# A decoder layer with routed experts on one core: scores over 128 rows, context turned by layout, and a new order at the seams

## The chip, the cores and the metric

One core of one Trainium2 chip. The metric is the device time of one execution in microseconds (us). Engines are named as the profile names them: PE is TensorE, PEld its weight loads, DVE VectorE, ACT ScalarE, POOL GpSimd, SP SyncE, which here issues DMAs only. A line number (L1232) is a line of the kernel before.

## The reference, cut to what matters

16 batches of 128 tokens of width 128, in 32-bit floats: self-attention with 16 heads of 64 and rotary positions, cross-attention to a context of 128 rows, a layer of 8 experts of which each token takes two, and a norm after each of the three.

```
for each batch b of 16:
    xn      = layernorm(x) * gamma + beta
    q, k, v = split(xn @ w_qkv)                       # 16 heads of 64
    q, k    = rotate(q), rotate(k)
    x1 = layernorm(x + softmax(q k^T / 8) v @ w_out + b_out)     # per head
    x2 = layernorm(x1 + softmax(causal(x1 ctx^T) / sqrt(128)) ctx)
    logits = (x2 @ gate_w + gate_b) / 0.9             # 8 experts
    two largest -> softmax over them
    y   = sum over the two of p * (gelu(x2 @ w1[e] + b1[e]) @ w2[e] + b2[e])
    out = layernorm(x2 + layernorm(y) * g + b)
```

## The kernel before

**Stages.** The five engines run streams written out by hand, kept together by semaphores. The batch stage is a loop of turns, b = -3 to 18 (`turns`), each with four slots. In turn b the scores and exponentials of batch b run beside the values and output projection of batch b-1, the cross-attention of b-2 and b-3, and the projections of b+1. The order inside a turn is fixed by `iteration(t)` of every engine. After batch 15 there are turns without scores, into which the first twelve of 46 expert tiles are put (`EARLY`, called by `drain(b, slot)`). Then tiles 12 to 45 run alone, and a tail mixes and normalises the last sets.

**Scores.** The rotated queries and keys are transposed on PE (`transpose_rot`, L1206; c = 0 and 2 are queries, 1 and 3 keys), four pairs of heads at a time, and ACT copies them into rotT with one copy of 128x512 (`rotT_copy`, L548). Each 128-row column block holds a pair of heads, 64 rows each. `scores` (L1226 to L1234) multiplies the 64 rows of one head: the quad t takes four pairs, all of them on the same side t % 2. Each matmul of 32-bit floats shows as two in the trace, so that a quad is 8. ACT then makes the exponentials with their sums (L531), POOL divides (L672), PE transposes the probabilities (L1240), ACT copies them, and PE multiplies with the values (L1252).

**Context.** SP loads the context of a batch (L411 to L415) into one of two buffers, after the cross product that read that buffer before. PE transposes it (L1220) beside x1 (L1219) and the centred x (L1223) in `turn_three`, ACT copies x1 and the context together (L563, 128x256), makes xn (L569, twice), and the dots (L1372) multiply the two. The cross product (L1356) reads the context as loaded.

**Tiles.** POOL scatters the tokens of a batch into slots by expert (L657). SP's `load(u)` reads the tile's row and expert from memory, then issues the loads of the tokens (L426) and of the first weights (L428); it waits for the scatters ahead of tile 0 and of the second group's first tile (u = 22). PE transposes a tile (`turn_tile`, L1286), multiplies (`hidden` L1296, `expert_out` L1308) with ACT's gelu between them (L497); DVE adds the bias (L952) and POOL sends the rows out (`send`, L697). In the loop over tiles ACT and DVE mix the first four sets of two batches at tiles set by MIX_AT: `gate_first` (ACT, L623) reads a pair of expert outputs, which SP loads with `pair` (L439) behind the loads of tile PAIRS_AFTER = 37 and the following ones; `mix` (DVE, L1085), `centre` (L1093), `add_residual` (L1106) and `last_norm` (L1117) follow one tile each. DVE's `gate_pair(1)` waits for an exponential of POOL (L649).

**Tail.** Sets 4 to 7 come after the last tile. POOL takes the roots of all norms (`root`, L257, with pow) and, for the last three sets, the last norm (L689). SP stores the sets in order (L447).

**Copies of the last turns.** ACT copies the transposed x2 (L596) behind the tile of slot 2, and PE's transposes of the cross probabilities (L1421) and the router (L1264) wait for it. DVE copies the logits (`logits_copy`, L824) one turn after the router, and PE's next cross product (L1356) waits for that copy.

## Time and profile before

| | before |
|---|---|
| median of 3 runs | 451.4 us (451.18 to 451.74) |
| the profiled execution | 453.11 us |
| its span | 451.3 us |
| mean granted clock of TensorE, of full speed | 0.954 |
| busy: PE, DVE, ACT, POOL | 390.5, 301.4, 298.2, 300.3 us |

The span runs from the first to the last instruction of one profiled execution; the time includes what lies around it. The windows view gives, for a stretch, the busy time of each engine, the granted TensorE clock as a share of full speed, and what the DMA engines did. The timeline lists instructions with their start and length, neighbours of one kind in one line, and in brackets the idle time of the engine before it and what ended it. A group of instructions shows count, busy time, mean length in ns, and the idle time ahead of them. The batch stage reaches to about 300 us, the tiles to about 420, the tail from there.

### The profile page before, as it was taken

The numbers are of one execution on the slowest core, as the hardware profiler recorded it, in microseconds if no ns is written. First come the engines' busy times: TensorE is split into PE (matmuls) and PEld (weight loads), VectorE is DVE, ScalarE is ACT, GpSimd is POOL, SyncE is SP. The second block draws the span as 40 slices with busy tenths as digits, with TensorE's granted clock in tenths as the row PEclk, the third lists the DMA queues.
The fourth block names the chain that finished last, engine by engine and source line by source line (L and its number), as shares of the span: only waits on it lengthen the run. The fifth ranks groups of instructions, "written<-read, shape, count | busy, mean of one in ns | idle before, by whom it ended". The sixth has DMA issues, their size and how long they took to land.

```text
span 451.3 us, 10694 instructions
## 1 busy us (share of the span) xinstructions
PE 390.5 (87%) x3073; PEld 342.3 (76%) x3073; DVE 301.4 (67%) x1012; ACT 298.2 (66%) x1060; POOL 300.3 (67%) x386
## 2 busy tenths in 40 slices
PE   3899999999999999999999999957778997999100
PEld 1678888888888888888878887746778997999100
DVE  5676787897887888976889788651242342368780
ACT  5487767777767778687776876854675675788110
POOL 3886675676677666769897787570445577667543
PEclk9999999999999999999999999995998999999755
DMA  7999200000000000000000000016344765796301
GB/s 246 322 407 354 60 1 8 7 1 8 7 2 6 3 7 7 4 12 26 15 26 6 20 21 12 20 53 182 107 141 123 200 191 159 220 285 191 98 31 35
DMA packets 31708, 40.88 MB, mean 91 GB/s; under 512 B 4130, under 2 KB 20548, under 8 KB 31652
## 3 DMA queue, kind: packets, MB, share of 16 engines
q1 hardware_dynamic: 28960, 34.87, 25.6%
q0 software_dynamic: 2496, 5.25, 3.3%
q8 instruction: 27, 0.44, 0.4%
q14 instruction: 29, 0.24, 0.2%
q10 hardware_dynamic: 196, 0.08, 0.1%
HBM read 24.84 MB, written 15.34 MB: 89 GB/s over the span
## 4 chain that ended last, share of the span: by engine, by line
PE 68%; DVE 8%; ACT 6%; POOL 6%; issue 5%; DMA 3%; SPq 1%; ACTq 1%; POOLq 0%; DVEq 0%
PE ps L1232 13%; PE ps L1240 7%; PE ps L1296 7%; PE ps L1252 6%; PE ps L1308 6%; PE ps L1396 6%; PE ps L1206 5%; PE ps L1183 4%; PE ps L1185 4%; PE ps L1184 4%; ACT probs L531 3%; PE ps L1356 1%; PE ps L1286 1%; POOL x_slots L657 1%; DVE sums L860 1%
## 5 line engine op out<-in xcount | busy, mean ns | idle before, releaser
L531 ACT ACTIVATE probs<-ps,negmax 128x128 f32<-128x128 f32 x256 | 90.8, 380 | 5.9 <-DVE negmax L804 5.8
L1232 PE MATMUL ps<-rotT 64*128 64x128 f32 x512 | 73.9, 285 | 0.6 <-ACT rotT L548 0.5
L497 ACT ACTIVATE g_sb<-ps,vec_cols 128x128 f32<-128x128 f32 x184 | 57.5, 365 | 23.8 <-PE ps L1296 23.4
L1232 PEld LDWEIGHTS ps<-rotT 64*128 64x128 f32 x512 | 61.7, 187 | 13.6 <-issue 6.8
L697 POOL DMA_INDIRECT y_tokens<-y_out,y_to x46 | 45.3, 985 | 40.0 <-DVE y_out L952 36.3
L538 ACT ACTIVATE probsT<-ps 128x512 f32<-128x512 f32 x64 | 38.3, 599 | 48.5 <-PE ps L1240 48.5
L672 POOL TENSOR_TENSOR probs<-probs,rden 128x512 f32<-128x512 f32 x64 | 66.7, 1042 | 1.7 <-DVE rden L809 1.4
L667 POOL TENSOR_TENSOR rot<-rope_cos,rope_sin 128x256 f32<-128x256 f32 x64 | 46.5, 726 | 19.8 <-DVE rope_sin L799 19.3
L1296 PE MATMUL ps<-xT,w_in 128*128 128x128 f32 x368 | 58.6, 284 | 0.7 <-ACT g_sb L497 0.7
L1308 PE MATMUL ps<-w_sb,g_sb 128*128 x368 | 57.0, 279 | 2.5 <-DVE y_out L952 2.5
L531 ACT ACTIVATION_READ_ACCUMULATOR probs<-ps,negmax 128x1 f32 x256 | 56.3, 220 | 0.0
L1308 PEld LDWEIGHTS ps<-w_sb,g_sb 128*128 128x128 f32 x368 | 49.5, 196 | 2.9 <-issue 2.9
L1296 PEld LDWEIGHTS ps<-xT,w_in 128*128 128x128 f32 x368 | 50.6, 200 | 0.9 <-issue 0.9
L257 POOL TENSOR_TENSOR norm_rstd<-norm_veps,half 128x1 f32<-128x1 f32 (+1 forms) x40 | 23.5, 587 | 41.0 <-DVE norm_veps L251 41.0
L804 DVE TENSOR_REDUCE negmax<-ps 128x4 f32<-128x512 f32 x64 | 43.7, 683 | 9.3 <-PE ps L1232 9.3
L1183 PE MATMUL ps<-wqkv_hi,xn_hi 128*128 128x512 f32 x96 | 44.6, 465 | 2.6 <-POOL xn_lo L729 1.5
L668 POOL TENSOR_TENSOR rot<-rope_cos,rope_sin 128x256 f32<-128x256 f32 x64 | 46.8, 731 | 0.0
L799 DVE TENSOR_TENSOR rope_cos<-ps,ropes 128x512 f32<-128x512 f32 x64 | 43.4, 678 | 4.3 <-PE ps L1185 4.1
L951 DVE TENSOR_TENSOR y_to<-x_in,routes 128x1 uint32<-128x1 f32 x46 | 8.7, 189 | 53.4 <-PE ps L1308 49.1
L799 DVE TENSOR_TENSOR rope_sin<-ps,ropes 128x512 f32<-128x512 f32 x64 | 43.4, 679 | 0.0
L1240 PE MATMUL ps<-ident,probs 128*128 128x128 f32 x256 | 42.4, 289 | 0.6 <-POOL probs L672 0.6
L548 ACT ACTIVATE rotT<-ps 128x512 f32<-128x512 f32 x64 | 38.0, 594 | 6.3 <-PE ps L1206 6.3
(131 smaller groups left out, 835.3 us busy)
## 6 DMA issues: line engine op xcount, KB each, us to landing
w_in<-in_L_ffn_w_dram SPq DMA_DIRECT2D x46, 256.0 KB, 2.9
x_slots<-zeros SPq DMA_DIRECT2D x8, 680.0 KB, 8.8
x_slots<-zeros SPq DMA_DIRECT2D x8, 408.0 KB, 8.2
x_in<-x_slots SPq DMA_DIRECT2D x46, 68.0 KB
y_pair<-y_tokens SPq DMA_DIRECT2D x8, 256.0 KB, 3.8
w_sb<-in_L_attn_w_qkv_dram SPq DMA_DIRECT2D x6, 256.0 KB, 4.6
ctx_in<-in_ctx_dram SPq DMA_DIRECT2D x16, 64.0 KB, 1.8
out_dram<-y_pair SPq DMA_DIRECT2D x8, 128.0 KB
```

The source lines that it names most:

```text
L497: ins = act.activation(g_sb[:, u % 2, f, :], h_ps[which][:, j * SLOTS:(j + 1) * SLOTS], ACT.Gelu, bias=vec_cols[:, bass.ds(e * FT + (2 + f ...
L531: e = act.activation(probs[:, t, h, :], score_ps[t % 2][:, h * N:(h + 1) * N], ACT.Exp, bias=negmax[:, t, h:h + 1], accum_out=den[:, t, h: ...
L667: pool.tensor_tensor(o[:, :, 0, :], co[:, :, 0, :], si[:, :, 1, :], ALU.add)
L668: pool.tensor_tensor(o[:, :, 1, :], co[:, :, 1, :], si[:, :, 0, :], ALU.add).then_inc(s_rot, 1)
L672: pool.tensor_tensor(probs[:, t, :, :], probs[:, t, :, :], rden[:, t, :].unsqueeze(2).to_broadcast([128, 4, N]), ALU.mult).then_inc(s_prob ...
L697: pool.indirect_dma_start(out=y_tokens, out_offset=bass.IndirectOffsetOnAxis(ap=y_to[:, n, :], axis=0), in_=y_out[:, n, :], in_offset=None ...
L799: ins = dve.tensor_tensor(dst[:, c % 2, :].rearrange("p (h j) -> p h j", j=HD), p, table, ALU.mult)
L1183: pe.matmul(proj_ps[c % 2], xn_hi[:, r, :], wqkv_hi[:, c, :], start=True, stop=False)
L1232: ins = pe.matmul(score_ps[t % 2][:, j * N:(j + 1) * N], rotT[rows_, r, 0, pair, :], rotT[rows_, r, 1, pair, :], start=True, stop=True)
L1240: ins = pe.transpose(probsT_ps[:, j * N:(j + 1) * N], probs[:, t, j, :], ident[:, :])
L1296: ins = pe.matmul(h_ps[which][:, j * SLOTS:(j + 1) * SLOTS], w1_in[:, n, f * 128:(f + 1) * 128], xT[:, u % 3, :], start=True, stop=True)
L1308: ins = pe.matmul(oe_ps[u % 2], g_sb[:, u % 2, f, :], w2_sb[:, bass.ds(e * F + f * D, D)], start=(f == 0), stop=(f == FT - 1))
```

## The change

1. Scores: the queries go into qT, which has two copies of each pair, in each of which the 64 rows of the other head are zero; the keys go into kT. A matmul now runs over all 128 rows. Each query copy of ACT becomes two of 64 rows. POOL clears the zero halves with two memsets ahead of all its other work.
2. Context: the host gives the context transposed as a further input. SP loads both forms, the transpose on PE goes, and ACT copies x1T alone. The dots wait for the load.
3. SP: the load of the last context stands behind the first four tile loads.
4. The x2T copy stands ahead of the tile of slot 2. DVE copies the logits of the last batches in the router's own turn.
5. The second `gate_pair` moves from tile 20 to tile 26, and each mix one tile ahead.
6. Tail: ACT takes the roots of sets 4 to 7 and DVE their reciprocals and last norms; DVE mixes and centres set by set.

The diff, cut to its core:

```diff
+            def deviation(self, act, n, k, at):
+
+                act.wait_ge(self.s_veps, n)
+                act.activation(self.veps[:, at:at + k], self.veps[:, at:at + k], ACT.Sqrt).then_inc(self.s_dev, 1)
+
+            def invert(self, dve, n, k, at):
+
+                dve.wait_ge(self.s_dev, n)
+                dve.reciprocal(self.rstd[:, at:at + k], self.veps[:, at:at + k]).then_inc(self.s_rstd, 1)
...
+            def load_ctx(n):
+                after(sp, s_cross, n - 1)
+                sp.dma_start(ctx_in[:, n % 2, :], ctx_kv[n]).then_inc(s_ctx[n % 2], 16)
+                sp.dma_start(ctxT_in[:, n % 2, :], ctx_t[n]).then_inc(s_ctx[n % 2], 16)
...
-                if t.has(-1):
-                    r = t.ring(-1)
-
-                    after(sp, s_cross, b - 2)
-                    sp.dma_start(ctx_in[:, r, :], ctx_kv[b - 1]).then_inc(s_ctx[r], 16)
+                if t.has(-1) and b < B:
+                    load_ctx(b - 1)
...
             for u in range(LEAD):
                 load(u)
+            load_ctx(B - 1)
...
             def rotT_copy(b, r, c):
                 act.wait_ge(s_rotT, 4 * b + c + 1)
-                act.activation(rotT[:, r, c % 2, 4 * (c // 2):4 * (c // 2) + 4, :],
-                               turn_ps.rearrange("p (a b) -> p a b", a=4), ACT.Copy).then_inc(s_rotT_sb, 1)
+                turned = turn_ps.rearrange("p (a b) -> p a b", a=4)
+                four = slice(4 * (c // 2), 4 * (c // 2) + 4)
+                if c % 2:
+                    act.activation(kT[:, r, four, :], turned, ACT.Copy).then_inc(s_rotT_sb, 1)
+                else:
+                    act.activation(qT[0:HD, r, 0, four, :], turned[0:HD], ACT.Copy)
+                    act.activation(qT[HD:128, r, 1, four, :], turned[HD:128], ACT.Copy).then_inc(s_rotT_sb, 1)
...
                 if t.has(-2):
-                    act.activation(x1ctxT[:, :, :].rearrange("p a b -> p (a b)"), turn_ps[:, 0:2 * N],
-                                   ACT.Copy).then_inc(s_x1ctxT_sb, 1)
+                    act.activation(x1T[:, :], turn_ps[:, 0:N], ACT.Copy).then_inc(s_x1T_sb, 1)
...
-                drain(b, 2)
                 if t.has(-3):
                     act.wait_ge(s_x2T, b - 2)
                     act.activation(x2T[:, t.ring(-3), :], turn_ps[:, 0:N], ACT.Copy).then_inc(s_x2T_sb, 1)
+                drain(b, 2)
...
-            for k in range(len(MIX_AT), len(SETS)):
+            act.activation(table[:, :], euler[:, :], ACT.Sqrt)
+            gate_first(FIRST_SETS - 1)
+            norm_f.deviation(act, FIRST_SETS, WIDE, (FIRST_SETS - 1) % Z_RING * WIDE)
+            norm_3.deviation(act, FIRST_SETS, WIDE, (FIRST_SETS - 1) % Z_RING * WIDE)
+            for k in range(FIRST_SETS, len(SETS)):
                 gate_first(k)
+            for norm in (norm_f, norm_3):
+                for k in range(FIRST_SETS, len(SETS)):
+                    norm.deviation(act, k + 1, WIDE, k % Z_RING * WIDE)
...
         def _(pool):
+            pool.memset(qT[HD:128, :, 0, :, :], 0.0)
+            pool.memset(qT[0:HD, :, 1, :, :], 0.0).then_inc(s_blank, 1)
+            pool.wait_ge(s_blank, 1)
             pool.wait_ge(s_half, 1)
...
-            k = FIRST_SETS - 1
-            norm_f.root(pool, k + 1, WIDE, k % Z_RING * WIDE)
-            norm_3.root(pool, k + 1, WIDE, k % Z_RING * WIDE)
-            for k in range(FIRST_SETS, len(SETS)):
-                norm_f.root(pool, k + 1, WIDE, k % Z_RING * WIDE)
-            for k in range(FIRST_SETS, len(SETS)):
-                norm_3.root(pool, k + 1, WIDE, k % Z_RING * WIDE)
-                last_norm(k)
...
-                if t.has(-4):
+                if t.has(-4) and b <= B:
                     logits_copy(b - 4)
...
+                if b >= B:
+                    logits_copy(b - 3)
                 drain(b, 3)
...
-                    logits_copy(B - 1)
...
-                if u == LATE + 8:
+                if u == LATE + 14:
                     gate_pair(1)
...
             k = FIRST_SETS - 1
             mix(k)
             centre(k)
+            invert(norm_f, k)
             add_residual(k)
+            invert(norm_3, k)
             last_norm(k)
             for k in range(FIRST_SETS, len(SETS)):
                 mix(k)
-            for k in range(FIRST_SETS, len(SETS)):
                 centre(k)
             for k in range(FIRST_SETS, len(SETS)):
+                invert(norm_f, k)
                 add_residual(k)
+            for k in range(FIRST_SETS, len(SETS)):
+                invert(norm_3, k)
+                last_norm(k)
...
-                    pe.transpose(turn_ps[:, 0:N], x1[:, t.ring(-2), :], ident[:, :])
-                    ins = pe.transpose(turn_ps[:, N:2 * N], ctx_in[:, t.ring(-2), :], ident[:, :])
+                    ins = pe.transpose(turn_ps[:, 0:N], x1[:, t.ring(-2), :], ident[:, :])
...
+                if b == 0 and t == 0:
+                    pe.wait_ge(s_blank, 1)
                 for j in range(4):
                     pair, side = head_of(t, j)
-                    rows_ = slice(HD * side, HD * side + HD)
-                    ins = pe.matmul(score_ps[t % 2][:, j * N:(j + 1) * N], rotT[rows_, r, 0, pair, :],
-                                    rotT[rows_, r, 1, pair, :], start=True, stop=True)
+                    ins = pe.matmul(score_ps[t % 2][:, j * N:(j + 1) * N], qT[:, r, side, pair, :], kT[:, r, pair, :],
+                                    start=True, stop=True)
...
-                    pe.matmul(small_ps, x1ctxT[:, 0, :], x1ctxT[:, 1, :], start=True, stop=True).then_inc(s_dots, 1)
+                    pe.wait_ge(s_ctx[t.ring(-2)], 32 * (b // 2))
+                    pe.matmul(small_ps, x1T[:, :], ctxT_in[:, t.ring(-2), :], start=True, stop=True).then_inc(s_dots, 1)
...
-MIX_AT = {0: 33, 1: 36, 2: 39, 3: 42}
+MIX_AT = {0: 32, 1: 35, 2: 38, 3: 41}
```

## Rows read from the trace of the kernel before

**Rows 1.** Windows: length, busy (count) of PE, PEld, DVE, ACT, POOL, PEclk, DMA, GB/s

```profile
60.20:202.12 141.92, 141.81 (x1133) 122.19 (x1133) 117.56 (x347) 105.49 (x398) 97.10 (x137) 1.00 0.02 6
...
202.12:221.00 18.88, 18.88 (x155) 16.55 (x155) 13.74 (x46) 15.19 (x60) 17.62 (x23) 1.00 0.06 20
...
303.75:313.98 10.23, 7.22 (x40) 6.59 (x41) 0.81 (x4) 4.09 (x10) 1.12 (x2) 0.50 0.71 187
337.87:341.28 3.41, 3.41 (x16) 3.37 (x17) 0.00 (x0) 1.18 (x4) 1.28 (x2) 0.50 0.15 46
```

**Rows 2.** Timeline of PE in turn 5: start, length, engine, line, operation

```profile
158.74 0.27 PE L1220 MATMUL ps<-ident,ctx_in 128*128 128x128 f32 x1
158.85 0.27 PE L1223 MATMUL ps<-ident,xc 128*128 128x128 f32 x1
159.05 1.16 PE L1232 MATMUL ps<-rotT 64*128 64x128 f32 x8
160.14 0.66 PE L1240 MATMUL ps<-ident,probs 128*128 128x128 f32 x4
160.63 0.60 PE L1206 MATMUL ps<-ident,rot 128*128 128x128 f32 x4
```

**Rows 3.** Timeline of ACT, the same part of that turn

```profile
157.28 0.59 ACT L548 ACTIVATE rotT<-ps 128x512 f32<-128x512 f32 x1
157.76 0.37 ACT L531 ACTIVATE probs<-ps,negmax 128x128 f32<-128x128 f32 x1
...
159.78 0.46 ACT L569 ACTIVATE xn_hi<-ps,vec_cols 128x128 fp32r<-128x128 f32 x1
```

**Rows 4.** Chain of waits of the first 8 us (first line); groups of instructions (others)

```profile
2.02 3.85 DMA vec_rows<-in_L_ffn_b_dram
...
L672 POOL TENSOR_TENSOR probs<-probs,rden 128x512 f32<-128x512 f32 x64 | 66.7, 1042 | 1.7 <-DVE rden L809 1.4
...
L788 DVE MEMSET zeros<- 128x1360 f32 x1 | 1.2, 1192 | 0.3 <-issue 0.3
```

**Rows 5.** Timelines of SP and POOL; DMA issues; tile x_slots, who waited (us, times)

```profile
300.00 0.33 SPq L415 DMA_DIRECT2D ctx_in<-in_ctx_dram  x1
301.49 0.35 SPq L426 DMA_DIRECT2D x_in<-x_slots  x1
...
294.71 0.96 POOL L657 DMA_INDIRECT x_slots<-x_all,rows  x1 [0.30 <-issue]
...
x_slots<-x_all,rows POOLq DMA_INDIRECT x32, 2.4
...
  PE ps L1286: 5.2, 2
```

**Rows 6.** Groups of instructions L1356 and L1421; timeline of PE near 337 us

```profile
L1356 PE MATMUL ps<-ctx_in,cprobsT 128*128 128x128 f32 x32 | 7.0, 300 | 3.0 <-DVE logits L824 2.8
...
L1421 PE MATMUL ps<-ident,cprobs 128*128 128x128 f32 x16 | 4.4, 276 | 3.2 <-ACT x2T L596 3.2
...
337.56 0.30 PE L1421 MATMUL ps<-ident,cprobs 128*128 128x128 f32 x1 [2.42 <-ACT x2T L596]
```

**Rows 7.** Timelines of PE, SP and ACT in the tiles

```profile
377.03 0.71 PE L1308 MATMUL ps<-w_sb,g_sb 128*128 x4 [2.50 <-DVE y_out L952]
...
394.62 0.38 SPq L439 DMA_DIRECT2D y_pair<-y_tokens  x1
...
397.79 0.69 ACT L623 ACTIVATE z<-y_pair,pair_g 128x128 f32<-128x128 f32 x2
```

**Rows 8.** Timeline of the tail; groups of instructions; operations of the closing line L100

```profile
439.92 5.09 SPq L447 DMA_DIRECT2D out_dram<-y_pair  x3
...
440.23 0.17 DVE L251 TENSOR_SCALAR norm_veps<-norm_mv 128x2 f32<-128x2 f32 x1
...
L689 POOL TENSOR_SCALAR y_pair<-z,norm_mv,norm_rstd 128x128 f32<-128x128 f32 x6 | 4.8, 812 | 0.3
...
L100 POOLq DRAIN  x1: 8093/8093/8093, 443.0 to 443.0; - x1
```

More of the change, by code:

```diff
@@ L153, in decoder_kernel @@
         hold = sb("hold", [128, 1])
+        table = sb("table", [128, 1])
         zeros = sb("zeros", [128, max(FULL) * W])
@@ L170, in decoder_kernel @@
         rot = sb("rot", [128, 2, CHUNK])
-        rotT = sb("rotT", [128, 2, 2, PAIRS, N])
+        qT = sb("qT", [128, 2, 2, PAIRS, N])
+        kT = sb("kT", [128, 2, PAIRS, N])
         v_sb = sb("v_sb", [128, 2, H * HD])
@@ L288, in decoder_kernel @@
         s_half = sem("half_set")
+        s_blank = sem("other_heads_blanked")
         s_zeros = sem("zeros_set")
@@ L442, in store @@
                 n0, n1 = SETS[k]
-                if k < FIRST_SETS:
-                    sp.wait_ge(s_res, k + 1)
-                else:
-                    sp.wait_ge(s_res_pool, k - FIRST_SETS + 1)
+                sp.wait_ge(s_res, k + 1)
                 sp.dma_start(out[n0:n1].rearrange("b p d -> p b d"), res[:, n0:n1, :]).then_inc(s_out, 16)
@@ L681, in shift @@
                                    ffnb_bc[:, :].unsqueeze(1).to_broadcast([128, n1 - n0, D]), ALU.add).then_inc(s_shifted, 1)
-            def last_norm(k):
-                n0, n1 = SETS[k]
-                at = k % Z_RING * WIDE
-                pool.wait_ge(norm_3.s_rstd, k + 1)
-                for i in range(n1 - n0):
-                    ins = pool.tensor_scalar(res[:, n0 + i, :], z2[:, k % Z_RING, i, :], norm_3.mv[:, at + i, 0:1],
-                                             norm_3.rstd[:, at + i:at + i + 1], ALU.subtract, ALU.mult)
-                ins.then_inc(s_res_pool, 1)
             def send(u):
@@ L1153, in _, with invert @@
                         add_residual(k)
+            def invert(norm, k):
+                norm.invert(dve, k - len(MIX_AT) + 1, WIDE, k % Z_RING * WIDE)
             k = FIRST_SETS - 1
@@ L1188, in turned_copied @@
             def turned_copied(b):
-                after(pe, s_x1ctxT_sb, made(b - 1, B))
+                after(pe, s_x1T_sb, made(b - 1, B))
                 after(pe, s_xn, made(2 * (b + 3), 2 * B))
@@ L1498 @@
     given = [(name, _np.ascontiguousarray(inputs[name])) for name in _INS] + list(shape_constants().items())
+    given.append(("ctx_t", _np.ascontiguousarray(_np.swapaxes(inputs["ctx_1024"], 1, 2))))
     for name, a in given:
```

16 lines of the change are left out of this document (7 added, 9 removed).

## The prediction

> **What bounds the kernel now.** I read the windows view first. Over eight turns of the batch stage (141.92 us) PE is busy for all but a tenth of a microsecond, ACT for 105.49 and DVE for 117.56 [rows 1]. A turn therefore takes 17.74 us, and it is PE's: whatever shortens PE's work there shortens the turn, until another engine's chain of waits ends later. In turns 10 to 14 the scatters lie on POOL and it comes close (17.62 busy of 18.88), so less can be won there. Next I read where PE, once the stage is over, waits: for the first tile's inputs [rows 5], in the last turns for two copies [rows 6], once in the tiles for VectorE [rows 7]. After two of these gaps the granted clock is 0.50, that is 1.2 GHz, for 10.23 and 3.41 us [rows 1]; before them it is 1.00. Last comes the tail, in which PE has nothing left and DVE, POOL and SP follow one another [rows 8].
>
> **Scores over 128 rows.** Ordinary 128-row matmuls of 128 columns start 0.11 us apart (158.74 to 158.85) [rows 2]. The first scores matmul starts 0.20 after the one in front of it, its group of eight takes 1.09 instead of 8 x 0.11 = 0.89, and the four transposes behind it 0.49 instead of 0.44 [rows 2]. That is 0.09 + 0.20 + 0.05 = 0.34 us for each change to 64 rows and back. I read it as the price of the change of rows, as nothing is reported as waited for. Two of the four score groups of a turn are followed by transposes and can lose the whole 0.34. The other two are followed by values, which use 64 columns and so change the shape themselves; there I count the way in alone, 0.09 and half of the 0.20, 0.19. With the context transpose that goes (0.11), PE is shorter by 2 x 0.34 + 2 x 0.19 + 0.11 = 1.17 us a turn.
>
> ACT pays for it. A copy of 128x512 holds the next operation back by 0.48 (157.28 to 157.76) [rows 3]; the q copy now is two copies of 64 partitions and as many elements, and it comes twice per batch: 2 x 0.48 = 0.96 more. ACT has room on average, 141.92 - 105.49 = 36.4 us in eight turns [rows 1], but not at every place. The copy at 157.28 stands ahead of four exponentials, of the x1 copy and of xn_hi, which ends at 160.24; PE's transposes at 160.63 wait for it, so the slack is 0.39 [rows 2, 3]. After the change ACT reaches that point 0.48 later, less 0.1 for an x1 copy with 128 columns fewer (an estimate, a quarter of 0.48), and PE 0.34 + 0.11 = 0.45 earlier. So a wait of 0.38 + 0.45 - 0.39 = 0.44 us appears and a turn gains 1.17 - 0.44, some 0.7. I take 0.7 for eleven turns and 0.3 for the five in which POOL is nearly full: **-9.2 us**. Bounds: 0 to -2 if the gap was no change of rows, -18.7 if ACT's wait doesn't come.
>
> The group shows one thing more: eight matmuls of 64 rows in 1.09 us are no faster than eight of 128 rows in 0.89 [rows 2], so they do not overlap, and the four heads of a group all sit in the same 64 rows. The Trainium skill, TensorE: Matmul & The Clock Gate, section "Why this matters for your kernels", speaks against this change: matmuls of few rows belong in distinct row groups, where they run concurrently. By that rule padding would take an overlap away; by the row there is none to take, and the sum goes by the row (the rule's case is the last rival).
>
> **Context by layout.** The second DMA of 64 KB per batch is issued by SP turns ahead of its use and hidden behind the wait for the former batch; the wait for it moves from the transpose to the dots. Nothing.
>
> **POOL at the start.** Two memsets of 2048 elements on 64 partitions now stand ahead of everything POOL does, and the first wait for its norm. No row has a POOL memset. DVE clears 1360 elements in 1.19 us, which gives 1.8 each; POOL's tensor operation on 512 elements takes 1.04, which gives 4.2 each [rows 4]. PE waits for the vector rows until 5.87 anyway [rows 4], so that the first 3.6 us are nearly hidden and 8.4 would add 4.3. The memset row is the nearer operation: **+0.3** (0 to +4.3).
>
> **First tile loads ahead of the last context.** SP now holds x_in(0) behind the load for batch 15, which it issues at 300.00 after a wait for the cross product of batch 13; the last scatter that this tile needs was issued at 294.71 and lands 2.4 us later, at 297.1 [rows 5]. SP needs some 1.2 us from the end of that issue to the next one (300.33 to 301.49) [rows 5], so the first load goes at about 298.2 and not 301.5, 3.3 us earlier. PE's two waits for x_in sum to 5.2, so that can be used. Behind it lie 10.23 us at 1.2 GHz with PE busy for 7.22 [rows 1]; at most half of the 7.22 comes back, and as PE still has a gap of 2 us there I count 1.2. **-4.5** (-2 to -6.5). The context load goes behind eight more issues but is used a turn later; SP's first tile loads wait for nothing else that it passes.
>
> **Copies of the last turns.** PE waited 3.2 us for x2T and 2.8 for logits, 2.42 of it at 337.56, where x2T stood behind the gelus of a tile and their table load [rows 6]. With x2T ahead of them PE goes on, and then meets the gelus, which now are 0.3 later; I leave 1.0 of the 3.2. Of the logits 2.0 lie in these turns. Of the 3.41 us at 1.2 GHz after that gap I count 1.0 back. 2.2 + 2.0 + 1.0: **-5.2** (-3 to -6.5).
>
> **gate_pair and the mixes.** DVE's second gate_pair waits for POOL's exponential and holds y_out up, at 377.03 PE waited 2.50 for it [rows 7]. Moved six tiles on, it waits for nothing: -2.5. But the first mix starts one tile earlier while SP issues the pair that it reads where it did, at 394.62. Before, ACT came to it at 397.79 without waiting, just as it landed [rows 7]. A tile is 17 matmuls x 0.11 = 1.9 us, so ACT now comes at 397.79 - 1.9 - 2.5 = 393.4 and waits up to 4.4. ACT's gelus stand behind that wait and PE behind the gelus: PE loses all but about half a microsecond, 3.9, and I add 1.3 for a clock that falls after such a gap. -2.5 + 3.9 + 1.3 = **+2.7** (-2.5 to +7).
>
> **Tail.** The last three sets' roots and six last norms (0.81 each) went through POOL; after DVE's last variance at 440.40 the output left at 444.6 to 445.0 [rows 8], and POOL's closing drain ran from 443.0 for 8.09 us and set the end at 451.1. Now POOL ends some 20 us earlier and the drain with it. DVE mixes and centres set by set, which fills its waits for the pairs, about -0.9; it gains six reciprocals of 0.17 (as its small operation) and six norms of 0.35, of which 3 x 0.17 lie ahead of the last variance and 2.3 behind. The last output leaves at 440.4 - 0.9 + 0.5 + 2.3 = 442.3, lands about 1.9 later, and the end is at 444.4: **-6.7** (-3 to -8.5). ACT's table for the root is loaded while ACT waits for pairs.
>
> **The sum**: 0.3 - 9.2 - 4.5 - 5.2 + 2.7 - 6.7 = -22.6 us. The profiled execution took 453.1 (span 451.3), which would become 430.5; it stands 1.7 above the median of 451.4, and there the forecast is **428.8 us**.
>
> **The rivals.**
> - PE keeps the whole 1.17 because ACT's copies of 64 partitions hide: 16 x 1.17 = 18.7 instead of 9.2, 419.3 us. For it: ACT is idle a quarter of the time; against: the slack of 0.39.
> - SP issues the pair earlier, as it follows PE's gain, and ACT doesn't wait: the part is -2.5 and not +2.7, 423.6 us. Against: its issue stands behind the loads in its queue, in a fixed order.
> - The change doesn't do what it says on PE: the gaps of 0.34 stay (they would come from the semaphores), ACT's copies hide, and only the transpose goes: the batch stage gives 1.8, the other parts 13.4, 436.2 us.
> - Slower: ACT's two extra copies lie in full on the path to the next scores, and PE gains nothing. They cost 16 x 0.96 = 15.4 against the 13.4 of the rest, 453.4 us. It decides from 0.84 us a turn upwards, 13.4 / 16. Against it stands ACT's idle quarter.
> - Slower, far less likely: matmuls of 64 rows did overlap in pairs, half of 0.89 for a group of eight. Padding then costs 0.44 x 4 groups x 16 = 28 us, less 13.4 and 1.8: 464 us. Against it: the pace of 1.09 for eight.
>
> **How the numbers follow.** Chances: forecast 0.46, whole PE gain 0.16, no wait for the pair 0.20, no gain on PE 0.14, slower by ACT 0.03, by a lost overlap 0.01. Range **419 to 438 us**: from the whole PE gain to the case without one with a poorer price at the start. About 0.2%, 0.9 us, is what a measurement can tell from no change; faster by more than that 0.95, within 0.01, slower 0.04.
>
> **What would show it.** In the trace after: scores at 0.11 from first to last, without the 0.20 in front; ACT's copies doubled, and a PE wait on xn_hi of about half a microsecond; x_in(0) near 298 less what the batch stage gave; no wait for x2T of over 1 us; a PE wait of about 4 us at the first mix, released by ACT; no POOL work in the tail, its drain early. A turn of more than 17.7 us, POOL's memsets of over 4 us each, or no wait at the first mix would show the forecast's terms wrong.

## The result and the profile after

The changed kernel takes 437.94 us (437.27 to 439.77, 4 runs) against 451.3 us of the kernel before, run beside it, a ratio of 0.9709 with a 95% interval of 0.9679 to 0.9739: 13.4 us faster, where 22.6 were forecast. The time stands at the upper edge of the range (438.0), and the gain is little more than half of the forecast. The profiled execution took 437.87 us, with a span of 436.0.

The table splits the two traces at instructions of PE (its first scores, the output projection of batches 0 and 14, the transposes of tiles 0, 13, 26, 35 and 45, the end of the span). Each entry is the time from the mark before, and the last column is set beside the terms of the sum.

| stretch | before, us | after, us | difference | forecast for it |
|---|---|---|---|---|
| start to the first scores | 18.93 | 18.49 | -0.4 | +0.3 |
| to the projection of batch 0 | 24.10 | 25.87 | +1.8 | batch stage |
| to the projection of batch 14 | 249.47 | 247.52 | -2.0 | batch stage, -9.2 in all |
| to tile 0 | 10.9 | 8.1 | -2.8 | -3.3 |
| to tile 13 | 46.7 | 38.8 | -7.9 | -5.2, and -1.2 of clock |
| to tile 26 | 28.4 | 25.5 | -2.8 | -2.5 |
| to tile 35 | 17.1 | 18.1 | +1.1 | 0 |
| to tile 45 | 19.0 | 24.2 | +5.2 | +5.2 |
| to the end | 36.8 | 29.4 | -7.4 | -6.7 |

Before rounding they sum to -15.3, the difference of the spans (451.3 and 436.0). Seven rows are within about 1.5 of their terms; together they give 15.1 us where 13.4 were forecast. The batch stage, from the first scores to the projection of batch 14 (273.6 us before, 273.4 after), gives 0.2 us where 9.2 were expected. Turn n is counted here from the output projection of batch n to the next one. Of the fourteen turns, 0 to 13, the first six win 1.8 us in all, four of these 0.37 each; the next four win 0.4 and the last four lose 0.2.

First the windows of the kernel after; the columns are those of [rows 1], which they answer to.

```profile
60.00:202.00 142.00, 137.54 (x1141) 121.72 (x1140) 120.65 (x352) 116.50 (x417) 97.72 (x138) 1.00 0.03 9
202.00:221.00 19.00, 18.49 (x156) 16.35 (x155) 13.43 (x43) 16.49 (x62) 17.71 (x24) 1.00 0.07 23
...
292.00:316.00 24.00, 17.83 (x132) 15.95 (x133) 9.69 (x40) 13.85 (x45) 10.02 (x11) 0.79 0.46 129
```

The batch stage is no longer PE's: of 142 us PE is busy for 137.54, and ACT for 116.50, not 105.49 in as long a stretch. In the 19 us after 202 POOL is busy for 17.71, as before, and the turn there, turn 9, is as long as it was (17.52 us and 17.54). Behind the first tiles the clock is down for a part, as before (0.79).

The same view of two stretches of the tiles, tile 0 to 13 and tile 35 to 45, each first of the kernel before and then of the one after:

```profile
303.40:350.12 46.72, 36.39 (x260) 33.52 (x261) 12.25 (x72) 27.84 (x78) 18.84 (x20) 0.85 0.50 139
300.00:338.81 38.81, 32.55 (x259) 31.02 (x260) 13.89 (x76) 27.12 (x78) 19.60 (x21) 0.87 0.58 159
```

```profile
395.53:414.50 18.97, 18.97 (x172) 18.97 (x171) 14.09 (x72) 15.61 (x57) 12.92 (x16) 1.00 0.92 265
382.46:406.62 24.16, 21.02 (x172) 20.70 (x171) 15.32 (x79) 16.19 (x59) 14.09 (x17) 0.93 0.74 222
```

In the first stretch PE stands 4.1 us less (10.3 to 6.3) and is busy 3.8 us less with as many matmuls. In the second it stands for 3.1 of the 5.2 us that are lost, and the same matmuls take 2.0 us longer at a lower clock. The clock of the first stretch varies from trace to trace: in that of experiment 7, whose program is the same as before up to there, it took 44.4 us and not 46.7. A difference of some two us in that row is therefore not the change's for certain.

PE in a turn, beside [rows 2]:

```profile
106.02 0.27 PE L1237 MATMUL ps<-ident,xc 128*128 128x128 f32 x1
106.13 1.06 PE L1247 MATMUL ps<-kT,qT 128*128 128x128 f32 x8
107.02 0.60 PE L1255 MATMUL ps<-ident,probs 128*128 128x128 f32 x4
107.97 0.63 PE L1222 MATMUL ps<-ident,rot 128*128 128x128 f32 x4 [0.35 <-ACT xn_hi L587]
```

The gaps are gone: the scores start 0.11 after the matmul in front and take 0.89 for eight. The rotated heads' transposes then come 0.95 behind the first ones, not 0.49, behind a new wait in which PE stands for 0.35. PE's work is shorter as forecast; what eats it is in the bracket, xn_hi.

ACT in the turn before and in the same one, beside [rows 3]:

```profile
94.73 0.60 ACT L552 ACTIVATE probsT<-ps 128x512 f32<-128x512 f32 x1 [1.46 <-PE ps L1255]
95.23 0.58 ACT L567 ACTIVATE qT<-ps 64x512 f32<-64x512 f32 x1
95.82 0.59 ACT L568 ACTIVATE qT<-ps 64x512 f32<-64x512 f32 x1
96.44 0.37 ACT L545 ACTIVATE probs<-ps,negmax 128x128 f32<-128x128 f32 x1
...
107.34 0.49 ACT L587 ACTIVATE xn_hi<-ps,vec_cols 128x128 fp32r<-128x128 f32 x1
```

The first query copy starts 0.50 after the copy in front of it. The second starts 0.59 later, and the exponentials 0.62 after that. The pair holds the next operation back by 1.21 us; the single copy did by 0.48. An extra copy therefore costs 0.73 and not 0.48.

POOL at the start, beside [rows 4]:

```profile
0.73 1.80 POOL L663 MEMSET qT<- 64x2048 f32 x1 [0.29 <-POOLq L1512]
2.57 1.80 POOL L664 MEMSET qT<- 64x2048 f32 x1
4.46 0.58 POOL L261 TENSOR_TENSOR norm_x_rstd<-norm_x_veps,half 128x1 f32<-128x1 f32 x1
```

Each memset takes 1.80, what VectorE's rate gave. POOL's first root is 0.48 later than it was, and the first scores are not.

The first tile, beside [rows 5] (PE's timeline):

```profile
300.00 0.30 PE L1301 MATMUL ps<-ident,x_in 128*128 128x128 f32 x1 [0.49 <-DMA x_in<-x_slots]
302.76 0.48 PE L1301 MATMUL ps<-ident,x_in 128*128 128x128 f32 x1 [2.46 <-DMA x_in<-x_slots]
```

The two waits for x_in, 5.2 us together, are 0.49 and 2.46: the first is nearly gone, the second stays.

The first pair (SP, ACT and PE in their timelines), beside [rows 7]:

```profile
382.58 0.39 SPq L455 DMA_DIRECT2D y_pair<-y_tokens  x1
```

```profile
386.45 0.69 ACT L641 ACTIVATE z<-y_pair,pair_g 128x128 f32<-128x128 f32 x2 [3.51 <-DMA y_pair<-y_tokens]
```

```profile
387.45 0.30 PE L1301 MATMUL ps<-ident,x_in 128*128 128x128 f32 x1 [2.92 <-ACT xT L505]
```

ACT stood 3.51 us for the pair, PE behind it 2.92, released by ACT's copy of the tile's transpose. This is the wait that was forecast; the stretch with it is the one at 0.93 above.

The tail, beside [rows 8] (the closing line's operations, and SP's stores):

```profile
L100 POOLq DRAIN  x1: 7980/7980/7980, 413.3 to 413.3; - x1
```

```profile
418.11 16.00 SPq L460 DMA_DIRECT2D out_dram<-y_pair  x4
```

POOL's drain still takes 8 us, but starts at 413.3 and is over long before SP's last store, whose issue ends at 434.1 (418.11 + 16.00).

### The profile page after: what moved, and what is told of

Same layout as the page of the kernel before. It is cut to its first block, busy times and chain, and to the rows that moved or that the text cites. A ratio compares the mean times of both kernels' runs of the same rounds, so it can differ in the third digit from the quotient of the medians.

```text
span 436.0 us, 10708 instructions
## 1 busy us (share of the span) xinstructions
PE 375.6 (86%) x3057; PEld 337.0 (77%) x3057; DVE 304.8 (70%) x1026; ACT 319.6 (73%) x1102; POOL 294.2 (67%) x374
## 4 chain that ended last, share of the span: by engine, by line
PE 44%; ACT 20%; DVE 14%; issue 8%; POOL 7%; DMA 5%; SPq 2%; ACTq 0%; DVEq 0%; POOLq 0%
ACT probs L545 8%; PE ps L1311 8%; PE ps L1323 7%; PE ps L1247 6%; PE ps L1267 4%; PE ps L1255 3%; PE ps L1222 3%; PE ps L1412 3%; ACT qT L568 2%; ACT qT L567 2%; ACT probsT L552 2%; PE ps L1199 2%; DVE rope_sin L808 2%; PE ps L1201 2%; DVE negmax L813 2%
## 5 line engine op out<-in xcount | busy, mean ns | idle before, releaser
L1247 PE MATMUL ps<-kT,qT 128*128 128x128 f32 x512 | 69.4, 279 | 0.5 <-ACT kT L565 0.5
L1247 PEld LDWEIGHTS ps<-kT,qT 128*128 128x128 f32 x512 | 62.5, 192 | 4.8 <-ACT kT L565 4.3
L695 POOL TENSOR_TENSOR rot<-rope_cos,rope_sin 128x256 f32<-128x256 f32 x64 | 46.7, 730 | 17.5 <-DVE rope_sin L808 17.2
L552 ACT ACTIVATE probsT<-ps 128x512 f32<-128x512 f32 x64 | 38.9, 608 | 23.9 <-PE ps L1255 23.8
L545 ACT ACTIVATION_READ_ACCUMULATOR probs<-ps,negmax 128x1 f32 x256 | 52.7, 206 | 0.0
L1222 PE MATMUL ps<-ident,rot 128*128 128x128 f32 x256 | 39.9, 279 | 6.9 <-ACT xn_hi L587 5.1
L261 POOL TENSOR_TENSOR norm_rstd<-norm_veps,half 128x1 f32<-128x1 f32 (+1 forms) x36 | 20.6, 573 | 35.3 <-DVE norm_veps L255 35.2
L1255 PE MATMUL ps<-ident,probs 128*128 128x128 f32 x256 | 40.7, 282 | 1.0 <-POOL probs L700 1.0
```

Source lines behind the costliest of these rows:

```text
L545: e = act.activation(probs[:, t, h, :], score_ps[t % 2][:, h * N:(h + 1) * N], ACT.Exp, bias=negmax[:, t, h:h + 1], accum_out=den[:, t, h: ...
L552: act.activation(probsT[:, t % 2, :, :].rearrange("p a b -> p (a b)"), probsT_ps, ACT.Copy).then_inc(s_probsT_sb, 1)
L1222: ins = pe.transpose(turn_ps[:, p * N:(p + 1) * N], rot[:, c % 2, p * 128:(p + 1) * 128], ident[:, :])
L1247: ins = pe.matmul(score_ps[t % 2][:, j * N:(j + 1) * N], qT[:, r, side, pair, :], kT[:, r, pair, :], start=True, stop=True)
L1255: ins = pe.transpose(probsT_ps[:, j * N:(j + 1) * N], probs[:, t, j, :], ident[:, :])
```

## The experiments

Theory: the 128 rows do shorten PE, but the second query copy is dearer on ACT than one copy's step, and so the turn is ACT's. Rivals: PE's gain was given away elsewhere (VectorE or GpSimd as the bound), or the copies' price is only that of two more instructions. Then: each of the other parts alone, to see whether the terms add up by their own merit. The ratios are to the kernel before, which ran beside each experiment; its median was between 452.2 and 453.3 there, so ratios are compared and not times. The changed kernel did not run beside them: where a ratio differs from its 0.9709 by two or three us alone, the stretches in the traces decide.

**1. Scores over 64 rows again, all else changed.**

```diff
-                    act.activation(qT[0:HD, r, 0, four, :], turned[0:HD], ACT.Copy)
-                    act.activation(qT[HD:128, r, 1, four, :], turned[HD:128], ACT.Copy).then_inc(s_rotT_sb, 1)
+                act.activation(rotT[:, r, c % 2, 4 * (c // 2):4 * (c // 2) + 4, :],
+                               turn_ps.rearrange("p (a b) -> p a b", a=4), ACT.Copy).then_inc(s_rotT_sb, 1)
...
-                    ins = pe.matmul(score_ps[t % 2][:, j * N:(j + 1) * N], qT[:, r, side, pair, :], kT[:, r, pair, :],
+                    ins = pe.matmul(score_ps[t % 2][:, j * N:(j + 1) * N], rotT[rows_, r, 0, pair, :],
+                                    rotT[rows_, r, 1, pair, :], start=True, stop=True)
```

> The changed kernel with the 64-row scores and the single copy of before (no memsets); all other parts stay. If the two query copies on ScalarE eat what PE wins, a turn of the batch stage is 17.6 us (17.73 less the context transpose of 0.11) against 17.36 after, the first turns lose nothing, and the time is within 2 us of the changed kernel, 436 to 440. If the 128 rows won their 0.7 us a turn and the loss is elsewhere, it is 8 to 11 us slower, about 447.

Measured: 436.43 us, ratio 0.9665 (0.9635 to 0.9695). Turns 2 to 5 take 17.63, the first stretch to the projection of batch 0 23.90, about as before. The windows of 60 to 150 us, first of the kernel after and then of this one:

```profile
60.00:150.00 90.00, 87.62 (x728) 77.73 (x727) 76.27 (x219) 72.77 (x266) 61.16 (x88) 1.00 0.03 9
```

```profile
60.00:150.00 90.00, 90.00 (x718) 77.40 (x717) 75.64 (x219) 64.76 (x254) 61.39 (x87) 1.00 0.03 9
```

Without the 128 rows PE is busy throughout and ACT has 8 us less to do. The whole is not slower for it; its interval meets that of the changed kernel, and in the traces its batch stage is 1.5 us shorter (271.9 and 273.4). So this part of the change was worth nothing by itself, rather a loss of a microsecond or two.

**2. Both query copies over 128 partitions, scaled by ones and zeros, no memsets.**

```diff
-                    act.activation(qT[0:HD, r, 0, four, :], turned[0:HD], ACT.Copy)
-                    act.activation(qT[HD:128, r, 1, four, :], turned[HD:128], ACT.Copy).then_inc(s_rotT_sb, 1)
+                    act.activation(qT[:, r, 0, four, :], turned, ACT.Copy, scale=own[:, 0:1])
+                    act.activation(qT[:, r, 1, four, :], turned, ACT.Copy, scale=own[:, 1:2]).then_inc(s_rotT_sb, 1)
```

> The changed kernel with the two query copies over all 128 partitions, each scaled by a column of ones and zeros, and no memsets. If two copies of 64 partitions are dear because they do not overlap (0.59 each from start to start where a copy of 128 partitions holds the next back by 0.48), ScalarE wins 0.25 us per pair, 0.5 a turn, and a turn goes from 17.36 to about 16.9: 5 to 8 us faster, 430 to 433. If the price is that of any two copies of one bank, the pair takes 1.2 as before and the time is that of the changed kernel, 438 plus or minus 1.

Measured: 436.46 us, ratio 0.9651 (0.9622 to 0.9679); a turn 17.30. ACT:

```profile
95.18 0.68 ACT L570 ACTIVATE qT<-ps,own 128x512 f32<-128x512 f32 x1
95.75 0.69 ACT L571 ACTIVATE qT<-ps,own 128x512 f32<-128x512 f32 x1
96.32 0.38 ACT L546 ACTIVATE probs<-ps,negmax 128x128 f32<-128x128 f32 x1
```

The 5 to 8 us did not come. A scaled copy of 128 partitions takes 0.68 and holds the next back by 0.57, so that the pair costs 1.14. The scale column made the copies 0.09 longer than the plain one of [rows 3], and took back what the overlap gave: this run can't tell the two accounts apart. The Trainium skill, ScalarE: Activation LUTs, section "What ACT_TABLE_LOAD costs", has both figures: a column operand adds some 93 ns, and activations back to back overlap by some 93 ns. The trace agrees with them here within 0.02 us, 0.09 more and 0.68 less 0.57.

**3. The second copy on the same half of the partitions.**

```diff
-            pool.memset(qT[0:HD, :, 1, :, :], 0.0).then_inc(s_blank, 1)
+            pool.memset(qT[HD:128, :, 1, :, :], 0.0).then_inc(s_blank, 1)
...
-                    act.activation(qT[HD:128, r, 1, four, :], turned[HD:128], ACT.Copy).then_inc(s_rotT_sb, 1)
+                    act.activation(qT[0:HD, r, 1, four, :], turned[0:HD], ACT.Copy).then_inc(s_rotT_sb, 1)
```

> The changed kernel, in which the second query copy also reads and writes partitions 0 to 63 instead of 64 to 127 (the heads of the upper rows get the lower heads' queries against zeroed rows: part of the scores is left wrong in value, their work is the same). If the change from one half of the partitions to the other is what keeps the two copies from overlapping, the second starts 0.48 us after the first and holds the next operation back by 0.48, a turn goes from 17.36 to about 16.9 and the time to 430 to 433. If two copies of one bank cost 0.6 each wherever they lie, the turn stays at 17.36 and the time at 436 to 439.

Measured: 432.41 us, ratio 0.9537 (0.9500 to 0.9575). ACT, and PE's wait in the same turn as above:

```profile
94.65 0.58 ACT L567 ACTIVATE qT<-ps 64x512 f32<-64x512 f32 x1
95.13 0.58 ACT L568 ACTIVATE qT<-ps 64x512 f32<-64x512 f32 x1
95.61 0.36 ACT L545 ACTIVATE probs<-ps,negmax 128x128 f32<-128x128 f32 x1
```

```profile
107.11 0.63 PE L1222 MATMUL ps<-ident,rot 128*128 128x128 f32 x4 [0.20 <-ACT xn_hi L587]
```

The second copy starts 0.48 after the first and holds the next back by 0.48. Nothing else differs from the changed kernel but the half that is read and written (and which rows POOL clears), so the 0.25 us per pair (1.21 less 0.96) are the price of going to the other half and back between neighbouring operations. The kernel leaves out the upper heads' queries, whose rows get the lower heads'; the work is the same. The turn is 17.08 and not 17.36: with the price that the forecast used, PE's turn would have shrunk by 0.65 from 17.73, and 0.7 were forecast. That holds for the ordinary turns, 2 to 5. The whole batch stage takes 269.0 us here, before 273.6 and in the changed kernel 273.4, so that at this price it would have given 4.6 of the 9.2 us; the stretch to the projection of batch 0 is 25.9, as long as in the changed kernel.

**4. The second query copy on VectorE.**

```diff
-                    act.activation(qT[0:HD, r, 0, four, :], turned[0:HD], ACT.Copy)
-                    act.activation(qT[HD:128, r, 1, four, :], turned[HD:128], ACT.Copy).then_inc(s_rotT_sb, 1)
+                    act.activation(qT[0:HD, r, 0, four, :], turned[0:HD], ACT.Copy).then_inc(s_rotT_sb, 1)
...
+            def q_copy(b, r, c):
+                dve.wait_ge(s_rotT, 4 * b + c + 1)
+                dve.tensor_copy(qT[HD:128, r, 1, 4 * (c // 2):4 * (c // 2) + 4, :],
+                                turn_ps.rearrange("p (a b) -> p a b", a=4)[HD:128]).then_inc(s_q_low, 1)
```

> The changed kernel with the second query copy of each pair made by VectorE instead of ScalarE. If ScalarE's copies bound the turn, it goes from 17.36 to 16.6 to 16.9, and the time falls by 7 to 11 us to 427 to 431. If VectorE (120.65 us busy of 142) takes over as the bound, or if PE's work was not shorter in the first place, the turn stays above 17.2 and the time within 2 us of the changed kernel.

Measured: 429.65 us, ratio 0.9509 (0.9479 to 0.9539), 2.0% of the time before less than the changed kernel. The windows of 60 to 150, and ACT's and DVE's copies in their timelines:

```profile
60.00:150.00 90.00, 89.55 (x748) 80.05 (x748) 85.32 (x238) 67.44 (x262) 64.08 (x91) 1.00 0.03 9
```

```profile
92.09 0.58 ACT L568 ACTIVATE qT<-ps 64x512 f32<-64x512 f32 x1
92.57 0.35 ACT L546 ACTIVATE probs<-ps,negmax 128x128 f32<-128x128 f32 x1
```

```profile
92.40 0.69 DVE L813 COPY qT<-ps 64x512 f32<-64x512 f32 x1
```

PE is busy for 89.55 of 90 us again, though VectorE now is for 85.32. The copy of the lower half alone lets the exponentials start 0.48 later, as the whole copy did. Turns 3 to 5 take 16.95 to 16.99, and the stretch to the projection of batch 0 takes 23.62, 2.25 less than in the changed kernel: the loss of the first turns was ACT's copies too. The theory holds; VectorE as the bound falls.

**5. The mixes at tiles 33, 36, 39, 42 again, all else changed.**

```diff
-MIX_AT = {0: 32, 1: 35, 2: 38, 3: 41}
+MIX_AT = {0: 33, 1: 36, 2: 39, 3: 42}
```

> The changed kernel with the mixes at tiles 33, 36, 39 and 42 as before. If ScalarE's early wait for the first pair costs what the trace shows (3.51 us on ScalarE, then a slower clock until tile 39), the stall at 387 is gone and the time falls by 3 to 5 us, 433 to 435. If the mixes themselves now end later in the tail, it is within 1 us of the changed kernel.

Measured: 436.23 us, ratio 0.9627 (0.9578 to 0.9676), its runs from 433.4 to 438.0. ACT, and two windows behind it:

```profile
387.75 0.69 ACT L641 ACTIVATE z<-y_pair,pair_g 128x128 f32<-128x128 f32 x2 [2.06 <-DMA y_pair<-y_tokens]
```

```profile
388.00:392.00 4.00, 3.03 (x19) 2.90 (x20) 2.28 (x12) 3.06 (x12) 1.69 (x2) 0.82 0.89 261
392.00:396.00 4.00, 4.00 (x30) 4.00 (x30) 2.88 (x15) 2.40 (x9) 2.19 (x3) 0.76 0.96 306
```

The expectation was wrong: a wait of 2.06 is left, and the clock falls behind it (0.82 and 0.76). SP issues the pair at 383.39, 0.07 behind the transpose of tile 35, where it stood 0.91 ahead of it before the change (394.62 and 395.53), and the pair is there only 4.4 us later. ACT comes 2.4 us behind that transpose, much as before (2.3). By the ratios the gain would be 3.7 us, their intervals all but touching; by the spans of the two traces it is nothing (436.2 and 436.0). It is unclear.

**6. The pairs behind the load of tile 34 instead of 37, on the kernel of experiment 4.**

```diff
-PAIRS_AFTER = 37
+PAIRS_AFTER = 34
```

> The changed kernel with the second query copy on VectorE and the pairs issued behind the load of tile 34 instead of 37. If ScalarE's wait for the first pair is only a matter of where SyncE issues it, the stall near 380 goes, the clock stays at full speed until the last tile, and from tile 35 to tile 45 it takes 19 us as before instead of 22 to 24: 3 to 5 us faster than the kernel with the copy alone (429.65), about 425. If the pairs now hold up the tile loads in SyncE's queue, a wait for the tokens of a tile takes its place and the gain is under 1 us.

Measured: 426.79 us, ratio 0.9428 (0.9388 to 0.9469) against 0.9509 without it, 3.7 us. No wait at the first mix, and the clock in the windows around it stays up:

```profile
376.00:380.00 4.00, 4.00 (x38) 4.00 (x38) 2.69 (x15) 3.28 (x13) 2.42 (x3) 1.00 0.95 299
380.00:384.00 4.00, 3.55 (x32) 3.36 (x31) 3.19 (x15) 2.71 (x10) 3.07 (x4) 1.00 0.96 288
384.00:388.00 4.00, 4.00 (x38) 4.00 (x37) 3.46 (x19) 3.27 (x12) 2.75 (x4) 1.00 0.81 219
```

From tile 35 to tile 45 it takes 20.1 us, not 22.1 as in experiment 4. The windows view of that stretch in experiment 4:

```profile
375.54:397.65 22.11, 19.38 (x172) 19.06 (x171) 14.95 (x78) 16.09 (x59) 13.72 (x16) 1.00 0.83 240
```

There ACT waited 3.10 us for the pair and PE stood for 2.7, yet the clock stayed at 1.00. So the wait was a matter of where SP issues the pair, and the 2.0 us of the traces are the wait alone. The time fell by more, 3.7 by the ratios; what makes the rest is not shown. A little of the other outcome came too: PE waits 0.45 for the tokens of a tile.

**7. The second gate_pair at tile 26 and the earlier mixes, alone on the kernel before.**

```diff
-                if u == LATE + 8:
+                if u == LATE + 14:
                     gate_pair(1)
...
-MIX_AT = {0: 33, 1: 36, 2: 39, 3: 42}
+MIX_AT = {0: 32, 1: 35, 2: 38, 3: 41}
```

> The kernel before with one part of the change: the second gate_pair at tile 26 and the mixes one tile earlier. If the gain of 2.5 at tile 25 is given back by ScalarE's wait for the first pair, as forecast (plus 2.7), the time is 0 to 4 us above before. If the wait is under 2 us and the clock stays up, it is 1 to 3 us faster than before.

Measured: 454.48 us, ratio 1.0054 (1.0018 to 1.0090): 0.8 to 4.1 us slower, 2.4 in the middle. ACT waits for the pair:

```profile
394.98 0.69 ACT L623 ACTIVATE z<-y_pair,pair_g 128x128 f32<-128x128 f32 x2 [2.89 <-DMA y_pair<-y_tokens]
```

The part loses by itself, as forecast (+2.7).

**8. The first tile loads ahead of the last context, alone on the kernel before.**

```diff
-                if t.has(-1):
+                if t.has(-1) and b < B:
...
             for u in range(LEAD):
                 load(u)
+            load_ctx(B - 1)
```

> The kernel before with one part of the change: the last context's load stands behind the first four tile loads. If the first tile's transpose moves from 303.4 to about 300 and that is passed on, 3 to 5 us faster than before, 447 to 448. If the time is only moved to the next wait (the x2T and logits copies of the last turns), within 1 us of before.

Measured: 449.25 us, ratio 0.9918 (0.9888 to 0.9948), 3.7 us faster. Tile 0's transpose stands at 300.2 and no longer waits, 3.3 us less after the projection of batch 14 than before (7.6 and 10.9); the one after it does:

```profile
302.83 0.48 PE L1288 MATMUL ps<-ident,x_in 128*128 128x128 f32 x1 [2.32 <-DMA x_in<-x_slots]
```

To tile 13 another 1.4 us are won, and 1.2 are lost between tiles 35 and 45 (20.2 and 19.0), where ACT now waits 0.64 for the first pair.

**9. The copies of the last turns, alone on the kernel before.**

```diff
+                if t.has(-3):
+                    act.wait_ge(s_x2T, b - 2)
+                    act.activation(x2T[:, t.ring(-3), :], turn_ps[:, 0:N], ACT.Copy).then_inc(s_x2T_sb, 1)
                 drain(b, 2)
-                if t.has(-3):
-                    act.wait_ge(s_x2T, b - 2)
-                    act.activation(x2T[:, t.ring(-3), :], turn_ps[:, 0:N], ACT.Copy).then_inc(s_x2T_sb, 1)
...
+                if b >= B:
+                    logits_copy(b - 3)
                 drain(b, 3)
```

> The kernel before with one part of the change: x2T ahead of the tile of slot 2, and the logits of the last batches copied in the router's turn. From the two traces tile 0 to tile 13 took 46.7 us before and 38.8 after; if that is this part alone, 7 to 8 us faster than before, about 444; if half of it belongs to the earlier first tile (a clock that does not fall), 3 to 5 us faster.

Measured: 445.62 us, ratio 0.9852 (0.9806 to 0.9899), 6.7 us faster. PE's waits between the projection of batch 15 and tile 13 now are these two:

```profile
319.49 0.68 PE L1297 MATMUL ps<-xT,w_in 128*128 128x128 f32 x4 [0.74 <-ACT g_sb L497]
...
332.69 0.68 PE L1297 MATMUL ps<-xT,w_in 128*128 128x128 f32 x4 [1.09 <-ACT g_sb L497]
```

No wait for x2T or logits is left in the last turns, only the gelus' 1.09, and from tile 0 to tile 13 it takes 36.95 us instead of 46.7. One us is lost again between tiles 26 and 35 (18.0 and 17.1).

**10. The tail of before, all else changed.** (The diff is the last part of the change turned back: roots and the last three sets' norms on GpSimd, VectorE's order mix, centre, add_residual by kind.)

```diff
-            act.activation(table[:, :], euler[:, :], ACT.Sqrt)
...
+            for k in range(FIRST_SETS, len(SETS)):
+                norm_3.root(pool, k + 1, WIDE, k % Z_RING * WIDE)
+                last_norm(k)
```

> The changed kernel with the tail of before: roots and the last three sets' norms on GpSimd, vector work in the order of before. If the tail's 7.4 us (from the last tile's transpose to the end, 36.8 before and 29.4 after) are this part's, 7 us slower than the changed kernel, about 445, and GpSimd's closing drain of some 8 us ends last again. If the earlier start of the mixes won them, less than 2 us slower.

Measured: 444.60 us, ratio 0.9789 (0.9730 to 0.9848). From the last matmul to the end it takes 30.7 us, after the change 24.4, before it 31.7. The closing line:

```profile
L100 POOLq DRAIN  x1: 8093/8093/8093, 435.6 to 435.6; - x1
```

The drain ends at 443.7, 0.2 before the span's end. The tail's 6 us in the traces are this part's; in the times the two ratios differ by 0.0080, 3.6 us, and their intervals leave about 1 to 7.

**11. 64-row scores with the pairs behind tile 34.** (The diffs of experiments 1 and 6 together.)

> The changed kernel with 64-row scores, one copy and no memsets, and the pairs behind tile 34. Beside the kernel with 128 rows, the second copy on VectorE and the same pairs (426.8) it shows what the 128 rows are worth once ScalarE is spared: by the turns (17.63 against 16.95, sixteen of them, less the start) 6 to 8 us, so 432 to 435. If the pairs' earlier issue is worth as much here as there (3 us), it lies 3 us under the kernel with 64 rows alone (436.4).

Measured: 431.39 us, ratio 0.9511 (0.9471 to 0.9550), against 0.9428 of experiment 6. So with ACT spared the 128 rows are worth 3.8 us by the ratios (about 1 to 6 by their intervals), less than the 6 to 8 expected. In the traces the stretch between the projections of batch 0 and batch 14 is 6.8 us shorter (241.2 and 248.0); the start, which in this trace was 1.4 shorter with 64 rows, and what follows give a part of it back.

**12. The logits copied at the end of the router's own turn, for every batch, on the kernel of experiment 6.**

```diff
-                if t.has(-4) and b <= B:
-                    logits_copy(b - 4)
...
-                if b >= B:
+                if t.has(-3):
                     logits_copy(b - 3)
```

> The kernel with the second query copy on VectorE and the pairs behind tile 34, and the logits of every batch copied at the end of the router's own turn instead of after the next turn's first maxima. If PE's waits for the logits in turns 11 to 14 (1.12 and 1.80 in the trace of the kernel without it) end last there, 1 to 3 us faster, 424 to 426. If those turns are set by GpSimd's scatters, the wait only moves and the time is the same, 426 to 427.5.

Measured: 422.85 us (421.01 to 425.51), ratio 0.9354 (0.9313 to 0.9394), 0.7% under experiment 6 and 6.5% under the kernel before. PE's waits (in us, times, longest), of the changed kernel and then of this one:

```profile
PE ps L1371 <- DVE logits L833: 5.6, 6, 1.8
PE ps L1222 <- ACT xn_hi L587: 5.1, 10, 0.7
```

```profile
PE ps L1266 <- POOL probs L700: 2.3, 3, 1.1
PE ps L1243 <- issue: 2.3, 3, 1.5
```

The waits for logits (5.6 us in the changed kernel, 4.5 in experiment 6, 1.8 at the longest) and for xn_hi are gone but for 0.2 and 0.5. In their place stand POOL's normalised probabilities, 2.3 in all, and as much at L1243, for which the profile names no cause. The copy counted in the ordinary turns too, as the cross product behind the rotated heads' transposes shows, in experiment 4 (the same kernel up to the tiles) and then here:

```profile
100.42 0.60 PE L1232 MATMUL ps<-ident,rot 128*128 128x128 f32 x4
101.16 0.46 PE L1384 MATMUL ps<-ctx_in,cprobsT 128*128 128x128 f32 x2
```

```profile
100.72 0.60 PE L1230 MATMUL ps<-ident,rot 128*128 128x128 f32 x4
101.15 0.39 PE L1382 MATMUL ps<-ctx_in,cprobsT 128*128 128x128 f32 x2
```

It comes 0.43 behind them and not 0.74. Turns 2 to 5 take 16.61, not 16.95 as in experiment 4, and that is PE's own length by the forecast (17.73 - 1.17 = 16.56); the four turns between the projections of batches 10 and 14 take 69.6 us, in experiment 6 71.7, in the changed kernel 73.2. So for a part of those turns it was not POOL's scatters that ended last but a logits copy that stood behind VectorE's maxima. Four turns of PE's own length would be 66.4; POOL's work still stands in the rest. This version beats both kernels.

## Why the prediction was wrong

- **PE's gain** was right: 0.34 for a change of rows and back, nothing of it is left in the rows that answer to [rows 2], and a turn is 16.61 in experiment 12. The Trainium skill, TensorEngine Tiling (Array Packing), section "Key Properties", says that a change of the tiling mode drains TensorE; the trace agrees, with 0.34 us as the price there and back, though no row shows the drain itself.
- **The step that failed** is ACT's payment: "the q copy now is two copies of 64 partitions and as many elements, and it comes twice per batch: 2 x 0.48 = 0.96 more". It is 2 x 0.73 = 1.46, because two neighbouring copies on different halves of the partitions do not overlap as two on the same do (experiment 3). The wait on xn_hi appeared where it was forecast, with 0.35 on PE, and an ordinary turn won 0.37 (17.73 to 17.36) instead of 0.7; 0.28 of the difference is the half (experiment 3). Over the stage the dearer copy makes 4.4 of the 9.0 us that are missing (273.4 less 269.0). The other 4.6 would be missing at the forecast's price too, more than half of them in the first turns.
- **The first turns** were costed as any other. They lost 1.8 us: PE's waits for POOL's, VectorE's and ACT's part of the chain from projection to scores grew from 0.5 to 3.2 in all. It is the second copy on ACT at either price, as the stretch is 25.9 us in experiment 3 too, but 23.9 without that copy (experiment 1) and 23.6 with it on VectorE.
- **Turns 6 to 9** were costed at 0.7 each (the last, after 202 us, at 0.3) and won 0.4 in all. PE waits there for xn_hi (1.0) and for the logits (1.1), a wait that the forecast has for the last turns alone. With the copies of experiment 3 they win 2.0.
- **Turns 10 to 14** were to win 0.3 each and won nothing (73.0 before and 73.2 after for 10 to 13). The forecast named POOL alone there; PE's waits for the logits, 2.8 us in all before [rows 6], grew to 5.6, in these four turns from 0.9 to 4.4, and experiment 12 gets 2 us by moving that copy. POOL's share of the rest was not tried.
- **The start's memsets**: 1.80 each as by the nearer row, and hidden.
- **First tile loads**: -2.8 in the trace and -3.7 alone, against -4.5. Alone the tiles start 3.3 earlier, as forecast, and the gap of some 2 us at the second tile, which was counted, is there (2.46, alone 2.32). What the forecast lacked is that 1.2 us are lost again between tiles 35 and 45, where ACT then waits for the first pair (experiment 8).
- **Last turns' copies**: -7.9 in the trace and -6.7 alone, against -5.2. PE's waits for them in the last turns all went; what was left at the gelus is the 1.0 that was counted, and PE stands 4.1 us less where 4.2 were forecast. It also is busy 3.8 us less with as many matmuls, so the clock gave more than the 1.0 here and 1.2 above that were counted; how much more is open, as that stretch differs by some two us between traces of the same program.
- **gate_pair and mixes**: +3.4 in the trace (-2.8, +1.1 and +5.2), +2.4 alone, against +2.7. The stall, the wait for the pair and the size were right: PE stood for 3.1 us where 3.9 were forecast, and the clock took 2.0 where 1.3 were added. The +1.1 was not forecast, and experiment 9, without this part, has it as well. It is a part of the change that loses.
- **Tail**: -7.4 against -6.7, with the drain no longer last. In the forecast's sum, 2.3 us should be 3 x 0.17 + 6 x 0.35 = 2.6, and 444.4 should be 442.3 + 1.9 = 444.2; the two slips all but cancel.
- Of the rivals, none was the case. The third, no gain on PE, gave 436.2 and was nearest in time, for another reason: PE did gain, and waits took nearly all of it. The fourth named the place, ACT's copies, but with PE's gain at nothing. That the time came out at the edge of the range is luck: the range ends there for the third rival's sake, and in the traces the other parts gave 1.7 us more than forecast.

Not tried: what in ACT keeps the two halves apart, and whether an order of copies exists that avoids it without VectorE.

## What to carry to other kernels

Price an instruction that is split in two by the time from its start to the next one's in a row with the same partitions and neighbours, not by the step of the whole one; where no such row exists, that is a bound to both sides. When the engine that bounds a stage is relieved, list for each engine the instruction that its next wait hangs on, however small: one small copy behind two larger ones cost some 2 us in four turns here, and 0.34 in each ordinary one once ACT was spared. A stall that is removed upstream moves everything behind it against the transfers, which keep their own pace; move their issue too.

## What the runs showed of the hardware

- A ScalarE copy of 64x512 from partitions 0 to 63, followed by an operation over all partitions or by another on the same half, holds it back by 0.48 us. Followed by a copy on partitions 64 to 127 it is 0.59, and that one holds back what follows by 0.62.
- A ScalarE copy of 128x512 with a scale column takes 0.68 us and not 0.59.
- GpSimd cleared 2048 elements of 64 partitions in 1.80 us, the rate of VectorE's memset (1360 in 1.19).
- GpSimd's closing drain took 8.09, 7.98 and 8.09 us (before, after, experiment 10) and between 7.7 and 8.1 in all fourteen traces, whatever stood in the kernel's tail.
- A group of eight matmuls over 64 rows, between others over 128, took 0.34 us more than one over 128 rows, for the change there and back.
- After ScalarE's wait of 2.06 us in the tiles the granted clock was 0.82 and 0.76 in the next windows of 4 us (experiment 5), and over tiles 35 to 45 it was 0.93 in the changed kernel and in experiment 7, after waits of 3.51 and 2.89. It stayed at 1.00 in experiments 1 and 4, after waits of 3.83 and 3.10, and in experiment 6 without one. What decides it is not shown.
